# A GAT edge pass in eight streams with one 32-lane score tile, and an own projection with stationary weights, in a four-layer graph network

## The chip, the core and the metric

The program runs on one core of one Trainium2 chip. The metric is the device time of one execution in microseconds (us). The engines are TensorE (PE, its weight loads PEld), VectorE (DVE), ScalarE (ACT), GpSimd (POOL) and SyncE (SP); data moves by DMA queues between HBM and the on-chip memories SBUF (128 partitions) and PSUM (banks of 128 x 512 f32).

## What is computed

Four graph layers with a residual and a layer norm after each, on 12,500 nodes of 128 features and 200,000 edges sorted by target (`dst`). The third layer is the one that the change rewrites:

```python
edge_index = jnp.stack([src, dst])
x = _layernorm(x + L0(x, weight, bias, src, dst, edge_type_8))   # relu(own + segment_max of messages)
x = _layernorm(x + L1(x, edge_index, W, b))                      # relu(segment mean)
x = _layernorm(x + L2(x, W, attn_l, attn_r, bias, src, dst))     # GAT, below
x = _layernorm(x + L3(x, ..., src, dst, edge_type_32, rule_ids)) # relational attention

def L2(feat, W, attn_l, attn_r, bias, src_idx, dst_idx):         # HEADS = 4, F_HEAD = 32
    ft = (feat @ W).reshape(N, HEADS, F_HEAD)
    el = jnp.einsum('nhf,hf->nh', ft, attn_l)
    er = jnp.einsum('nhf,hf->nh', ft, attn_r)
    e = jax.nn.leaky_relu(el[src_idx] + er[dst_idx], negative_slope=0.2)
    m = jax.ops.segment_max(e, dst_idx, num_segments=N)
    a = jnp.exp(e - m[dst_idx])
    s = jax.ops.segment_sum(a, dst_idx, num_segments=N)
    alpha = a / jnp.where(s[dst_idx] > 0, s[dst_idx], 1.0)
    out = jax.ops.segment_sum(ft[src_idx] * alpha[:, :, None], dst_idx, num_segments=N)
    return (out + bias.reshape(1, HEADS, F_HEAD)).reshape(N, HEADS * F_HEAD)
```

The first layer's own projection is `hw[-1] + bias[-1]`, that is x @ weight[8] + bias[8].

## The kernel before

Edges are padded to 200,704, 392 tiles of 512 (T = 4 groups of P = 128), nodes to 12,800, 25 node steps of 512. Eleven phases follow one another with a barrier of all engines between them: a front that builds the first table, the edge pass e0 (maximum), the bounds of the segments (`make_bounds`), node phase n1, e1 (sum), n2, e2 (GAT), n3, e3 (relational scores), n4, e4 (weighted mix) and n5.

An edge pass (`edge_pass`, one function for all kinds) works through the 392 tiles with rings of four buffers. GpSimd gathers 4 x 128 source rows per tile with indirect DMAs (L670). TensorE turns them so that features lie on partitions and edges along the free axis (L690). Segments are contiguous, so VectorE reduces them with running scans along the edges; a `cap` or `keep` mark restarts the scan where a segment begins. TensorE turns the result back (L730), ScalarE evacuates it and stores all rows; the next node phase gathers the last row of each segment.

In e2 the target's score row is needed for every edge. Node phase n2 scatters it into `first_rows` at the first edge of the segment (every other row holds a filler, written beside e1 by SyncE's queue). SyncE loads these rows, TensorE turns them (L701), and VectorE spreads them with a scan (`fill`, L781). Scores come from two products added in PSUM (L711, L712); ScalarE scales a copy (L940), VectorE takes the maximum of both (`leaky`, L796), then runs the maximum (L804), the difference (L830), the weighting of the rows (L839, after ScalarE's copy of the turned rows, L934), and the sums of weights (L847) and rows (L855). The score lines work on all 128 partitions, although the four heads have four different scores: each head's score stands on its 32 partitions.

The order on each engine is written by hand: `run` goes over the tiles with a list of stages and their offsets, for VectorE running maximum 0, weigh -1, difference 0, weight sum -1, fill +2, row sum -1, leaky +1. Engines wait for each other's semaphores; `hold` waits and then passes a mark on.

Node phase n1 (`node_phase`, kind "max") computes per 512 nodes, among other things, the own projection (`own_rows`, L1193 and L1194: per 128 nodes one product and one product with a row of ones for the bias), two turns of the normalised rows (L1174) and the next table's product (L1183).

Of the kernel before, what the change touches and what calls it, by code (L numbers as in the profile page):

```python
# [27 lines left out]
P = 128  # L28
T = 4
# [60 lines left out]
class Kernel:  # L90
# [27 lines left out]
    def sb(self, ctx, name, shape, dt=F32):  # L118
        return ctx.enter_context(self.nc.sbuf_tensor(name, shape, dt))
# [8 lines left out]
def front_phase(K, table0, x_cols):  # L128
# [30 lines left out]
    K.first_rows = K.dram("first_rows", (K.EP + K.NP, P))  # L159
    K.idx0 = K.dram("idx0", (P, NT), I32)  # L160
# [8 lines left out]
    with ExitStack() as t:  # L169
# [4 lines left out]
        right = sb(t, "right", [P, P])  # L174
# [25 lines left out]
        pw2r, pv, pk = pprod[:, 0:P], pprod[:, P:P + HEADS], pprod[:, 2 * P:2 * P + RELS]  # L200
# [12 lines left out]
        LOADS = 16  # L213
# [32 lines left out]
        def _(act):  # L246
# [9 lines left out]
            load(K.b1[:, :], io["b1"].partition_broadcast(P))  # L256
            load(K.w2[:, 0:P], io["w2"])
# [25 lines left out]
            def put_tables(s):  # L283
                if s.n == 10:
# [9 lines left out]
            act.wait_ge(stored, 16 * 5)  # L294

        @block.gpsimd
        def _(pool):
# [1225 lines left out]
```

## Time and profile before

| | us |
|---|---|
| median of 3 runs | 12725.56 (12724.08 to 12725.62) |
| profiled execution | 12719.74 |
| its span | 12717.7 |
| TensorE / VectorE / ScalarE / GpSimd busy | 7704.8 / 8638.0 / 4821.3 / 8841.9 |
| front, e0, bounds | 229, 1975, 7 |
| n1, e1, n2 | 245, 1974, 262 |
| e2, n3 | 2651, 315 |
| e3, n4 | 2542, 272 |
| e4, n5 | 2050, 196 |

The page lists per engine the busy time and the number of instructions, then the granted clock of TensorE in tenths of full speed, the DMA traffic (2542 MB, 200 GB/s on average), and the groups of instructions by line. Busy shares over the whole span mix phases with different limits, so each phase is read by itself. The phases' borders are where the engines stand at a barrier.

### The profile page before, as it was taken

The numbers are of one execution on the slowest core, as the hardware profiler recorded it, in microseconds if no ns is written. First come the engines' busy times: TensorE is split into PE (matmuls) and PEld (weight loads), VectorE is DVE, ScalarE is ACT, GpSimd is POOL, SyncE is SP. The second block draws the span as 40 slices with busy tenths as digits, with TensorE's granted clock in tenths as the row PEclk, the third lists the DMA queues.
The fourth block names the chain that finished last, engine by engine and source line by source line (L and its number), as shares of the span: only waits on it lengthen the run. The fifth ranks groups of instructions, "written<-read, shape, count | busy, mean of one in ns | idle before, by whom it ended". The sixth has DMA issues, their size and how long they took to land. (4 is left out here: it accounts for less than half of the span.)

```text
span 12717.7 us, 176940 instructions
## 1 busy us (share of the span) xinstructions
PE 7704.8 (61%) x32797; PEld 4922.6 (39%) x32797; DVE 8638.0 (68%) x12201; ACT 4821.3 (38%) x9291; POOL 8841.9 (70%) x8654
## 2 busy tenths in 40 slices
PE   7444444733333346666666677888888876666662
PEld 3333333533333334444444433444444424444441
DVE  5545544322222259999999968999999917777767
ACT  0111111211111125555555546666666643333334
POOL 2777777477777778888888865555555567777775
PEclk8555555555555568888888899999999988888886
DMA  8555555466666645555555588888888878989885
GB/s 278 131 132 132 131 132 129 141 185 184 184 185 184 176 124 138 139 138 139 138 139 138 138 282 263 282 281 281 282 281 282 276 278 249 256 254 257 252 249 153
DMA packets 3078227, 2542.02 MB, mean 200 GB/s; under 512 B 556964, under 2 KB 2682664, under 8 KB 3078120
## 3 DMA queue, kind: packets, MB, share of 16 engines
q1 hardware_dynamic: 1617840, 1025.35, 28.8%
q10 hardware_dynamic: 1182168, 941.99, 22.4%
q0 software_dynamic: 278112, 573.54, 18.5%
q8 instruction: 33, 0.54, 0.0%
q14 instruction: 74, 0.61, 0.0%
HBM read 1370.76 MB, written 1168.89 MB: 200 GB/s over the span
## 5 line engine op out<-in xcount | busy, mean ns | idle before, releaser
L670 POOL DMA_INDIRECT e_g<-table,e_ix x6272 | 6576.4, 1049 | 2762.0 <-issue 1804.3
L690 PE MATMUL e_pg<-ident,e_g 128*128 128x128 f32 x7840 | 1714.9, 358 | 3074.4 <-DMA e_g<-table,e_ix 2297.6
L690 PEld LDWEIGHTS e_pg<-ident,e_g 128*128 128x128 f32 x7840 | 1144.0, 180 | 3579.2 <-issue 1839.4
L993 ACT ACTIVATE e_out<-e_po 128x512 f32<-128x512 f32 x1960 | 1160.1, 592 | 3605.7 <-PE e_po L730 3504.9
L670 POOL DMA_INDIRECT e_g<-table_rel,e_ix x1568 | 1479.6, 944 | 560.0 <-issue 450.6
L730 PE MATMUL e_po<-ident,e_o 128*128 128x128 f32 x7840 | 1611.6, 344 | 18.5 <-ACT e_out L996 8.4
L878 DVE TENSOR_TENSOR_SCAN e_o<-e_keepr,e_o,e_pg 128x512 f32<-128x512 bf16 x392 | 501.8, 1280 | 1465.0 <-PE e_pg L690 1465.0
L730 PEld LDWEIGHTS e_po<-ident,e_o 128*128 128x128 f32 x7840 | 1283.8, 184 | 533.0 <-issue 491.8
L878 DVE TENSOR_TENSOR_SCAN e_o<-e_capr,e_o,e_pg 128x512 f32<-128x512 bf16 x392 | 501.7, 1280 | 982.4 <-PE e_pg L690 943.4
L701 PE MATMUL e_pf<-ident,e_first 128*128 128x128 f32 x4704 | 843.6, 309 | 427.5 <-DVE e_spread L781 377.0
L711 PE MATMUL e_ps<-e_gs,left 128*128 128x512 f32 x784 | 513.0, 741 | 900.2 <-DVE e_spread L781 897.8
L781 DVE TENSOR_TENSOR_SCAN e_spread<-e_capr,e_spread,e_pf 128x512 f32<-128x512 bf16 x784 | 991.4, 1265 | 29.1 <-issue 14.6
L701 PEld LDWEIGHTS e_pf<-ident,e_first 128*128 128x128 f32 x4704 | 647.8, 161 | 803.6 <-DVE e_spread L781 477.5
L781 DVE TENSOR_TENSOR_SCAN e_pf<-e_capr,e_pf 128x512 f32<-128x512 bf16 x392 | 506.3, 1292 | 613.4 <-PE e_pf L701 599.2
L983 ACT ACTIVATE e_a<-e_d 128x512 f32<-128x512 f32 x392 | 246.9, 630 | 1410.3 <-DVE e_d L884 1404.2
L724 PE MATMUL e_ps<-e_a,quarter 128*128 128x512 f32 x784 | 553.3, 798 | 24.6 <-ACT e_at L988 23.3
L956 ACT ACTIVATE e_grow<-e_d 128x512 f32<-128x512 f32 x784 | 489.2, 624 | 183.8 <-DVE e_d L830 181.8
L847 DVE TENSOR_TENSOR_SCAN e_ss<-e_grow,e_ss,e_ps 128x512 f32<-128x512 f32 x392 | 501.7, 1280 | 77.5 <-ACT e_ps L965 68.1
L804 DVE TENSOR_TENSOR_SCAN e_mprev<-e_sc,e_mprev,e_capr 128x512 f32<-128x512 f32 x392 | 503.4, 1284 | 30.4 <-DVE e_sc L796 20.0
L818 DVE TENSOR_TENSOR_SCAN e_mprev<-e_ps,e_mprev,e_capr 128x511 f32<-128x511 f32 x392 | 502.1, 1281 | 14.0
L712 PE MATMUL e_ps<-e_spread,ident 128*128 128x512 f32 x784 | 511.6, 742 | 0.0
L940 ACT ACTIVATE e_t<-e_ps 128x512 f32<-128x512 f32 x392 | 234.3, 598 | 727.8 <-PE e_ps L712 727.5
(191 smaller groups left out, 14217.2 us busy)
## 6 DMA issues: line engine op xcount, KB each, us to landing
rows<-e_out ACTq DMA_DIRECT2D x1176, 256.0 KB
e_first<-first_rows SPq DMA_DIRECT2D x1176, 256.0 KB
e_capr<-cap SPq DMA_DIRECT2D x1568, 128.0 KB
rows_rel<-e_out ACTq DMA_DIRECT2D x392, 512.0 KB
rows_gat<-e_out ACTq DMA_DIRECT2D x392, 264.0 KB
table_rel<-n_wide ACTq DMA_DIRECT2D x200, 512.0 KB
e_g<-table,e_ix POOLq DMA_INDIRECT x6272
e_keepr<-keep SPq DMA_DIRECT2D x784, 128.0 KB, 3.8
```

The source lines that it names most:

```text
L670: pool.indirect_dma_start(g[s.k][:, j, :], None, table, bass.IndirectOffsetOnAxis(ix[s.k][:, j:j + 1], 0)).then_inc(s_g[s.k], 16)
L690: ins = pe.transpose(bank[:, j * P:(j + 1) * P], g[s.k][:, j, :], K.ident[:, :])
L701: ins = pe.transpose(pf[s.k % NF][:, j * P:(j + 1) * P], first[s.k][:, j, :], K.ident[:, :])
L711: pe.matmul(bank[:, :], K.left[:, :], gs[s.k][:, :], start=True, stop=False)
L712: pe.matmul(bank[:, :], K.ident[:, :], spread[s.k][:, :], start=False, stop=True).then_inc(scored, 1)
L724: pe.matmul(bank[:, :], K.quarter[:, :], a[s.k][:, :], start=True, stop=True).then_inc(scored, 1)
L730: ins = pe.transpose(po[0][:, j * P:(j + 1) * P], o[s.k][:, j * P:(j + 1) * P], K.ident[:, :])
L781: dve.tensor_tensor_scan(out[:, :], cap[s.k][:, :], pf[s.k % NF][:, :], carry[:, B - 1:B], ALU.min, ALU.max).then_inc(filled, 1)
L804: dve.tensor_tensor_scan(mprev[s.k][:, :], sc[:, B * s.k:B * (s.k + 1)], cap[s.k][:, :], mprev[s.prev][:, B - 1:B], ALU.max, ALU.min).then ...
L818: dve.tensor_tensor_scan(mprev[s.k][:, 1:B], ps[s.k % NS][:, 0:B - 1], cap[s.k][:, 1:B], mprev[s.k][:, 0:1], ALU.max, ALU.min).then_inc(ma ...
L878: dve.tensor_tensor_scan(o[s.k][:, :], mark[s.k][:, :], pg[s.k % NG][:, :], o[s.prev][:, B - 1:B], op0, op1).then_inc(scanned, 1)
L993: ins = act.activation(out[s.k][:, :, 0:P], po[0][:, :].rearrange("p (t f) -> p t f", f=P), ACT.Copy)
```

## The change

**Pass e2** is a function of its own, `gat_pass`. The edges are cut into STREAMS = 8 contiguous pieces of 25,088, and one of 49 steps takes 512 edges of each. The 4 + 4 head scores el and er of a node stand as columns in its row of the gathered table (136 wide). `first_rows` gives way to `first4`, four floats per edge, which the front fills and n2 scatters into. ScalarE collects the el columns of all eight streams, TensorE turns them and the er rows into [32, 512] (8 streams x 4 heads), and VectorE computes fill, leaky, maximum, differences and weight sum once per step on 32 partitions. Per stream TensorE spreads four lanes over 128 partitions with two products against `K.lanes` (weights, and the factor by which a running sum shrinks when the maximum grows), ScalarE evacuates both, and VectorE multiplies the turned rows in PSUM and scans them. Each stream keeps its running row sum in one buffer `o[c]`. Where a node's segment crosses from one stream into the next, its partial results are joined after the last step and its row is written again; for that the bounds stage stores the table `last_idx`.

**Node phase n1** computes the own projection as one product of 512 columns with the weights stationary, ScalarE adds the bias while it evacuates, and four turns bring it back.

The diff, cut to its core:

```diff
+    K.first4 = K.dram("first4", (K.EP + K.NP, HEADS))
...
+                if s.n == 4:
+                    act.wait_ge(chain, 1)
+                    act.dma_start(K.first4[0:EP, :].rearrange("(p a n) h -> p a (n h)", p=P, a=14),
+                                  K.filler[:, 0:EP * HEADS // P // 14].unsqueeze(1)
+                                  .to_broadcast([P, 14, EP * HEADS // P // 14])).then_inc(stored, 16)
...
+        @block.sync
+        def _(sp):
+            sp.wait_ge(lasts, 2)
+            sp.dma_start(K.last_idx.rearrange("(s p) a -> p s a", p=P), nidx[:, :, :]).then_inc(stored, 16)
+            sp.wait_ge(stored, 16)
...
+def gat_pass(K, table, idx, rows_out, dst_lin):
...
+        ix = pair("ix", (P, STREAMS, T), I32)
+        g = pair("g", (P, STREAMS * T, GW))
+        e4 = pair("e4", (P, T, STREAMS, HEADS))
...
+                hold(sp, free, er_turned, done(s, D))
+                far = K.first4[0:K.EP, :].rearrange("(c n p) h -> p c n h", c=STREAMS, p=P)
+                for j in range(T):
+                    sp.dma_start(e4[s.k][:, j, :, :], far[:, :, bass.ds(s.n * T + j, 1), :]
+                                 .rearrange("p c o h -> p c (o h)")).then_inc(s_in[s.k], 16)
+                hold(sp, free, lowered, done(s, D))
+                for h in range(HEADS):
+                    sp.dma_start(cap[s.k][h:LANES:HEADS, :], K.cap.rearrange("(c n) -> c n", c=STREAMS)
+                                 [:, bass.ds(s.n * B, B)]).then_inc(s_in[s.k], 16)
...
+            sp.dma_start(ends[:, :, :],
+                         rows_out[0:K.EP, :].rearrange("(c n) f -> n c f", c=STREAMS)[EC - 1, :, :]
+                         .partition_broadcast(STREAMS)).then_inc(s_ends, 16)
...
+            def gathers(s):
...
+                pool.wait_ge(s_ix[s.k], 16 * (s.turn + 1))
+                for c in range(STREAMS):
+                    b = Slot(s, c)
+                    hold(pool, issued, turned, slots_done(b, 2 * STREAMS))
+                    for j in range(T):
+                        pool.indirect_dma_start(g[s.k][:, c * T + j, :], None, table,
+                                                bass.IndirectOffsetOnAxis(ix[s.k][:, c, j:j + 1], 0)
+                                                ).then_inc(s_g[s.k][c], 16)
...
+            pool.indirect_dma_start(rows_out, bass.IndirectOffsetOnAxis(target[:, 0:1], 0), fixed[:, :],
+                                    None).then_inc(s_fixed, 16)
...
+            def turn_scores(s):
...
+                pe.wait_ge(staged, done(s))
...
+            def front(b):
...
+                pe.wait_ge(s_g[b.k][b.c], 16 * T * (b.s.turn + 1))
+                pe.wait_ge(scanned, slots_done(b, 2))
+                for j in range(T):
+                    ins = pe.transpose(pg[b.parity][:, j * P:(j + 1) * P], g[b.k][:, b.c * T + j, 0:P], K.ident[:, :])
+                ins.then_inc(turned, 1)
+                pe.wait_ge(exped_a, done(b.s))
+                pe.wait_ge(evac_a, slots_done(b, 1))
+                pe.matmul(pa[:, :], K.lanes[:, b.c, :], a[b.k][:, :], start=True, stop=True).then_inc(widened_a, 1)
+                pe.wait_ge(exped_g, done(b.s))
+                pe.wait_ge(evac_g, slots_done(b, 1))
+                pe.matmul(pw[:, :], K.lanes[:, b.c, :], grow[b.k][:, :], start=True, stop=True).then_inc(widened_g, 1)
...
+            def body(s):
+                for c in range(STREAMS):
+                    if c == 5:
+                        turn_scores(Step(s.i, s.raw + 1, D))
+                    front(Slot(s, c))
+                    if c == 0:
+                        turn_small(s)
+                    turn_back(Slot(s, c - 2))
...
+            def scores(s):
...
+                dve.tensor_tensor_scan(sp_[k][:, :], cap[k][:, :], per[0:LANES, :], sp_[p][:, B - 1:B],
+                                       ALU.min, ALU.max).then_inc(filled, 1)
...
+                dve.tensor_tensor(x[k][:, :], pel[0:LANES, :], sp_[k][:, :], ALU.add).then_inc(added, 1)
...
+                dve.scalar_tensor_tensor(sc[k][:, :], x[k][:, :], SLOPE, x[k][:, :], ALU.mult, ALU.max).then_inc(leaked, 1)
...
+                dve.tensor_copy(top[k][:, 0:1], top[p][:, B:B + 1]).then_inc(carried, 1)
...
+                dve.tensor_tensor_scan(top[k][:, 1:B + 1], cap[k][:, :], sc[k][:, :], top[k][:, 0:1],
+                                       ALU.min, ALU.max).then_inc(maxed, 1)
...
+                dve.tensor_tensor(da[k][:, :], sc[k][:, :], top[k][:, 1:B + 1], ALU.subtract).then_inc(diffed_a, 1)
+                dve.tensor_tensor(low[k][:, :], top[k][:, 0:B], cap[k][:, :], ALU.min).then_inc(lowered, 1)
...
+                dve.tensor_tensor(dg[k][:, :], low[k][:, :], top[k][:, 1:B + 1], ALU.subtract).then_inc(diffed_g, 1)
...
+                dve.tensor_tensor_scan(den[k][:, :], grow[k][:, :], a[k][:, :], den[p][:, B - 1:B],
+                                       ALU.mult, ALU.add).then_inc(denned, 1)
...
+                dve.tensor_tensor(pg[b.parity][:, :], pg[b.parity][:, :], ab[b.parity][:, :],
+                                  ALU.mult).then_inc(weighed, 1)
...
+                dve.tensor_tensor_scan(o[b.c][:, :], gb[b.parity][:, :], pg[b.parity][:, :], o[b.c][:, B - 1:B],
+                                       ALU.mult, ALU.add).then_inc(scanned, 1)
...
+            def body(s):
+                for c in range(STREAMS):
+                    weigh(Slot(s, c - 1))
+                    sum_rows(Slot(s, c - 1))
+                    if c == 6:
+                        scores(Step(s.i, s.raw + 1, D))
+                    if c == 7:
+                        sum_weights(Step(s.i, s.raw + 1, D))
...
+            def stage_el(s):
...
+                for c in range(STREAMS):
+                    act.wait_ge(s_g[s.k][c], 16 * T * (s.turn + 1))
+                act.wait_ge(el_turned, done(s, D))
+                act.activation(el[s.k][:, :, :, :], g[s.k][:, :, P:P + HEADS].rearrange("p (c t) h -> p t c h", t=T),
+                               ACT.Copy).then_inc(staged, 1)
...
+                act.activation(ab[b.parity][:, :], pa[:, :], ACT.Copy).then_inc(evac_a, 1)
...
+                act.activation(gb[b.parity][:, :], pw[:, :], ACT.Copy).then_inc(evac_g, 1)
...
+            def body(s):
+                for c in range(STREAMS):
+                    if c == 5:
+                        stage_el(Step(s.i, s.raw + 1, D))
+                    if c == 7:
+                        exps(Step(s.i, s.raw + 1, D))
+                    evacuate(Slot(s, c))
+                    if c == 1:
+                        copy_small(s)
+                    store(Slot(s, c - 2))
+                    put(Slot(s, c - 3))
...
+                    pool.indirect_dma_start(K.first4 if kind == "sum" else K.first_rows, bass.IndirectOffsetOnAxis(K.nidx[:, s.n * T + j, 1:2], 0),
...
+            def own_product(s):
+                pe.wait_ge(s_ld[s.k], 16 * n_ld * (s.turn + 1))
+                pe.wait_ge(own_flipped, done(s, 1))
+                pe.matmul(ownt[:, :], K.w0[:, RELS0 * P:(RELS0 + 1) * P], xin[s.k][:, :],
+                          start=True, stop=True).then_inc(own_made, 1)
...
             def own_rows(s):
-                pe.wait_ge(s_ld[s.k], 16 * n_ld * (s.turn + 1))
+                pe.wait_ge(own_flipped, done(s))
                 pe.wait_ge(owned_used, done(s, 2))
-                at = slice(RELS0 * P, (RELS0 + 1) * P)
                 for j in range(T):
                     q = slice(j * P, (j + 1) * P)
-                    pe.matmul(own[s.k % 2][:, q], xin[s.k][:, q], K.w0[:, at], start=True, stop=False)
-                    ins = pe.matmul(own[s.k % 2][:, q], K.ones[0:1, :], K.b0[0:1, at], start=False, stop=True)
+                    ins = pe.transpose(own[s.k % 2][:, q], own_sb[s.k][:, q], K.ident[:, :])
                 ins.then_inc(owned, 1)
...
-                run_flat(N, R, [(own_rows, 1), (turn, -1), (multiply, -1)])
+                pe.sem_inc(own_made, CREDIT)
+                run_flat(N, R, [(own_product, 2), (turn, -1), (own_rows, 1), (multiply, -1)])
...
+            def flip_own(s):
+                act.wait_ge(own_made, done(s))
+                act.wait_ge(owned, done(s, R))
+                act.activation(own_sb[s.k][:, :], ownt[:, :], ACT.Identity,
+                               bias=K.b0own[:, 0:1]).then_inc(own_flipped, 1)
...
+                run_flat(N, R, [(norm_x, -1), (flip_own, 2), (flip, -1), (root, 0)])
...
-        edge_pass(K, "e2", "gat", table[1], io["src_t"], rows_gat)
...
+        gat_pass(K, table[1], io["src_t"], rows_gat, io["dst"])
```

VectorE in e2, one tile of the loop before (scans stand as SCALAR_TENSOR_TENSOR; `e_mprev` is the running maximum, `e_gs` the rows, `e_ss` the weight sums, `e_o` the row sums, `e_sc` the scores):

```order
L804 SCALAR_TENSOR_TENSOR e_mprev<-e_sc,e_mprev,e_capr 128x512
L839 TENSOR_TENSOR e_gs<-e_a,e_gs 128x512
L830 TENSOR_TENSOR e_d<-e_sc,e_mprev 128x512
L847 SCALAR_TENSOR_TENSOR e_ss<-e_grow,e_ss,e_a 128x512
L781 SCALAR_TENSOR_TENSOR e_spread<-e_capr,e_spread,e_pf 128x512
L855 SCALAR_TENSOR_TENSOR e_o<-e_grow,e_o,e_gs 128x512
L796 TENSOR_TENSOR e_sc<-e_ps,e_t 128x512
```

Each of the seven stands once per tile of 512 edges.

VectorE in e2 now, the score block within a step and the first stream behind it:

```order
L1341 SCALAR_TENSOR_TENSOR e_spread<-e_cap,e_spread,e_per 32x512
L1345 TENSOR_TENSOR e_x<-e_pel,e_spread 32x512
...
L1348 SCALAR_TENSOR_TENSOR e_sc<-e_x 32x512
L1350 COPY e_top<-e_top 32x1
L1353 SCALAR_TENSOR_TENSOR e_top<-e_cap,e_top,e_sc 32x512
L1357 TENSOR_TENSOR e_da<-e_sc,e_top 32x512
L1358 TENSOR_TENSOR e_low<-e_top,e_cap 32x512
L1361 TENSOR_TENSOR e_dg<-e_low,e_top 32x512
...
L1379 TENSOR_TENSOR e_pg<-e_pg,e_ab 128x512
...
L1389 SCALAR_TENSOR_TENSOR e_o<-e_gb,e_o,e_pg 128x512
L1371 SCALAR_TENSOR_TENSOR e_den<-e_grow,e_den,e_a 32x512
```

Seven operations on 128 partitions for 512 edges became two; the other nine serve 8 x 512 edges on 32 partitions.

TensorE in e2, one tile before:

```order
L711 MATMUL e_ps<-e_gs,left 128x512
L712 MATMUL e_ps<-e_spread,ident 128x512
L701 MATMUL e_pf<-ident,e_first 128x128 x4
L690 MATMUL e_pg<-ident,e_g 128x128 x4
L730 MATMUL e_po<-ident,e_o 128x128 x4
L734 MATMUL e_po<-ident,e_ss 128x128 x4
```

The first two make the scores of a tile, the next two turn a later tile, the last two turn an earlier one back.

TensorE in e2 now, where the next step's scores are turned ahead of stream 5 (`e_pel` and `e_per` are the score banks, `e_pa` and `e_pw` the spread weights and factors):

```order
L1271 MATMUL e_pel<-ident,e_el 32x128 x4
L1277 MATMUL e_per<-ident,e_e 32x128 x4
L1298 MATMUL e_pg<-ident,e_g 128x128 x4
L1302 MATMUL e_pa<-e_a,lanes 128x512
L1305 MATMUL e_pw<-e_grow,lanes 128x512
L1314 MATMUL e_po<-ident,e_o 128x128 x4
```

The turn of the scores stands in TensorE's line ahead of stream 5 of the step before, and what stands behind it waits for the landing of the next step's last gather.

TensorE in n1 before (`n1_own` the own projection, `n1_pt` the turned rows, `n1_pm` the products):

```order
L1174 MATMUL n1_pt0<-ident,n1_xn2 128x128 x4
L1183 MATMUL n1_pm0<-w1t,n1_xt2 128x128 x2
L1183 MATMUL n1_pm1<-w1t,n1_xt2 128x128 x2
L1193 MATMUL n1_own1<-w0,n1_xin1 128x128
L1194 MATMUL n1_own1<-b0,ones 128x128
...
L1174 MATMUL n1_pt1<-ident,n1_xn3 128x128 x4
```

The pair of L1193 and L1194 stands four times between two turns.

TensorE in n1 now (`n1_ownt` is the projection with features on partitions):

```order
L1723 MATMUL n1_ownt<-n1_xin1,w0 128x512
L1704 MATMUL n1_pt0<-ident,n1_xn2 128x128 x4
L1731 MATMUL n1_own0<-ident,n1_own_sb0 128x128 x4
L1716 MATMUL n1_pm0<-w1t,n1_xt2 128x128 x4
L1723 MATMUL n1_ownt<-n1_xin2,w0 128x512
```

Four pairs of products became one product of 512 columns, and the turn back stands behind the turn of the normalised rows.

## Rows read from the trace of the kernel before

**Rows 1.** Windows by stage: front, e0, n1, e1, e2, e3; window, then busy times.

```profile
core 0: us, PE busy (x) PEld busy (x) DVE busy (x) ACT busy (x) POOL busy (x), PEclk, DMA share, GB/s
0.00:229.00 229.00, 190.38 (x509) 86.45 (x509) 145.97 (x234) 16.27 (x27) 2.85 (x13) 0.98 0.94 341
229.00:2204.00 1975.00, 912.16 (x4704) 730.97 (x4704) 983.82 (x1571) 234.11 (x392) 1479.58 (x1568) 0.50 0.54 131
2211.00:2456.00 245.00, 216.26 (x700) 160.45 (x700) 106.52 (x450) 59.98 (x151) 94.31 (x100) 0.50 0.48 135
2456.00:4430.00 1974.00, 770.52 (x3136) 614.56 (x3136) 501.89 (x394) 234.17 (x392) 1479.72 (x1568) 0.50 0.66 183
4692.00:7343.00 2651.00, 1723.49 (x7840) 1118.40 (x7840) 2592.80 (x2848) 1528.23 (x3137) 2136.48 (x1568) 0.89 0.53 137
7658.00:10200.00 2542.00, 2064.97 (x9016) 1108.80 (x9016) 2365.39 (x3136) 1696.76 (x3137) 1478.17 (x1566) 0.99 0.88 278
```

**Rows 2.** VectorE's groups by line, 5000 to 7000 us (e2); busy, mean ns, idle before.

```profile
L847 DVE TENSOR_TENSOR_SCAN e_ss<-e_grow,e_ss,e_a 128x512 f32<-128x512 f32 x300 | 384.2, 1281 | 0.0
L804 DVE TENSOR_TENSOR_SCAN e_mprev<-e_sc,e_mprev,e_capr 128x512 f32<-128x512 f32 x299 | 383.9, 1284 | 23.7 <-DVE e_sc L796 15.8
L855 DVE TENSOR_TENSOR_SCAN e_o<-e_grow,e_o,e_gs 128x512 f32<-128x512 f32 x299 | 377.9, 1264 | 0.0
...
L830 DVE TENSOR_TENSOR e_d<-e_sc,e_mprev 128x512 f32<-128x512 f32 x299 | 205.1, 686 | 0.0
L839 DVE TENSOR_TENSOR e_gs<-e_a,e_gs 128x512 f32<-128x512 f32 x299 | 201.0, 672 | 0.0
```

**Rows 3.** GpSimd's gathers in e1 (2800:4200), e2 (5000:7000) and e3 (8000:10000).

```profile
L670 POOL DMA_INDIRECT e_g<-table,e_ix x1122 | 1058.9, 944 | 342.0 <-issue 331.3 <-DMA e_ix<-in_src_t 10.7
...
L670 POOL DMA_INDIRECT e_g<-table,e_ix x1196 | 1636.4, 1368 | 364.4 <-issue 358.0 <-DMA e_ix<-in_src_t 6.4
...
L670 POOL DMA_INDIRECT e_g<-table,e_ix x1248 | 1178.4, 944 | 821.8 <-DMA e_ix<-in_src_t 485.6 <-issue 336.2
```

**Rows 4.** Timeline of e2, GpSimd: start, duration, operation, wait before it.

```profile
6011.63 1.93 POOL L670 DMA_INDIRECT e_g<-table,e_ix  x1 [0.30 <-issue]
```

**Rows 5.** Timeline of n1, TensorE: from one turn to the next.

```profile
2427.62 1.11 PE L1174 MATMUL n_pt<-ident,n_xn 128*128 128x128 f32 x4
...
2429.42 2.07 PE L1183 MATMUL n_pm<-w1t,n_xt 128*128 128x128 f32 x8 [0.69 <-ACT n_xt L1418]
...
2436.91 1.11 PE L1174 MATMUL n_pt<-ident,n_xn 128*128 128x128 f32 x4
```

**Rows 6.** Timeline of e2, TensorE and ScalarE, two places 14 us apart.

```profile
6006.08 1.02 PE L712 MATMUL e_ps<-e_spread,ident 128*128 128x512 f32 x2
...
6006.94 0.60 PE L701 MATMUL e_pf<-ident,e_first 128*128 128x128 f32 x4
...
6007.38 0.60 PE L690 MATMUL e_pg<-ident,e_g 128*128 128x128 f32 x4
...
6008.15 0.60 ACT L934 ACTIVATE e_gs<-e_pg 128x512 f32<-128x512 f32 x1 [0.41 <-PE e_pg L690]
...
6020.25 1.91 PE L712 MATMUL e_ps<-e_spread,ident 128*128 128x512 f32 x2
...
6021.96 1.06 PE L701 MATMUL e_pf<-ident,e_first 128*128 128x128 f32 x4
...
6022.81 1.06 PE L690 MATMUL e_pg<-ident,e_g 128*128 128x128 f32 x4
```

**Rows 7.** Timeline of e2, GpSimd: the stage's first gather.

```profile
4700.94 0.97 POOL L670 DMA_INDIRECT e_g<-table,e_ix  x1 [14.54 <-DMA e_ix<-in_src_t]
```

**Rows 8.** Timeline of the bounds stage, VectorE: its last operation.

```profile
2209.31 0.27 DVE L516 TENSOR_TENSOR nidx<-b_shift_if,b_node_f 128x100 int32<-128x100 f32 x1
```

**Rows 9.** DMA queues, 600:2000 (e0) and 2800:4200 (e1): packets, MB, share of 16 engines.

```profile
q1 hardware_dynamic: 80745, 37.40, 12.3%
...
q1 hardware_dynamic: 121049, 110.86, 27.1%
```

More of the change, by code:

```diff
@@ L142, in front_phase @@
     K.b0 = sb(c, "b0", [P, (RELS0 + 1) * P])
+    K.b0own = sb(c, "b0own", [P, 1])
     K.w1t = sb(c, "w1t", [P, P])
     K.b1 = sb(c, "b1", [P, P])
-    K.w2 = sb(c, "w2", [P, 2 * P])
-    K.left = sb(c, "left", [P, P])
+    K.w2 = sb(c, "w2", [P, P + 2 * HEADS])
+    K.lanes = sb(c, "lanes", [STREAMS * HEADS, STREAMS, P])
     K.b2 = sb(c, "b2", [P, P])
@@ L256, in _ @@
             load(K.b1[:, :], io["b1"].partition_broadcast(P))
+            load(K.b0own[:, :], io["b0"][RELS0:RELS0 + 1, :].rearrange("r f -> f r"))
             load(K.w2[:, 0:P], io["w2"])
@@ L313, in _ @@
                                pattern=[[0, HEADS], [-1, RELS]], channel_multiplier=1).then_inc(masks, 1)
+            pool.memset(K.lanes[:, :, :], 0.0).then_inc(masks, 1)
+            pool.wait_ge(masks, 8)
+            pool.affine_select(out=K.lanes[:, :, :].rearrange("q c (h f) -> q c h f", h=HEADS),
+                               in_=K.lanes[:, :, :].rearrange("q c (h f) -> q c h f", h=HEADS),
+                               compare_op=ALU.not_equal, fill=1.0, base=0,
+                               pattern=[[HEADS, STREAMS], [1, HEADS], [0, P // HEADS]],
+                               channel_multiplier=-1).then_inc(masks, 1)
             pool.wait_ge(ids_in, 16)
@@ L1024, in _, with __init__, slots_done @@
                     act.wait_ge(s_wide[k], 16 * (NB // RING))
+STREAMS = 8
+LANES = STREAMS * HEADS
+GW = P + 2 * HEADS
+class Slot:
+    def __init__(self, s, c):
+        whole = c // STREAMS
+        self.c = c % STREAMS
+        self.s = Step(s.i, s.raw + whole, 2)
+        self.k = self.s.k
+        self.q = STREAMS * self.s.n + self.c
+        self.parity = self.c % 2
+        self.four = self.c % 4
+        self.uses4 = 2 * self.s.n + self.c // 4
+def slots_done(b, back=0):
+    return b.q + (2 * STREAMS + 1 - back)
@@ L1351, in make @@
                 dve.wait_ge(product, done(s))
+                if kind == "max":
+                    dve.tensor_tensor(h[s.k][:, :, :], pm[s.k % 2][:, :].rearrange("p (t c) -> p t c", t=T),
+                                      K.b1[:, :].unsqueeze(1).to_broadcast([P, T, P]), ALU.add).then_inc(made, 1)
+                    return
                 for q in range(2):
@@ L1354, in make @@
                     here = h[s.k][:, 2 * q:2 * q + 2, :]
-                    if kind == "max":
-                        ins = dve.tensor_tensor(here, bank, K.b1[:, :].unsqueeze(1).to_broadcast([P, 2, P]), ALU.add)
-                    elif kind == "sum":
+                    if kind == "sum":
                         ins = dve.tensor_copy(here, bank)
```

385 lines of the change are left out of this document (364 added, 21 removed).

## The prediction, made before the changed kernel was run

> **What bounds the kernel now.** I read the stages first, then the stage with most time. The windows by stage [rows 1] cut the span of 12717.7 us; of the edge passes the GAT pass, e2, is the longest at 2651 us. In it VectorE is busy 2593 us, while the two passes with little work per edge, e0 and e1, take 1975 and 1974 us with VectorE at a half and a quarter. So e2 pays 6.7 us for a tile of 512 edges where e0 and e1 pay 5.0, and the difference, 1.7 us x 392 tiles, is about the most that can leave e2 while the gathers stay as they are.
>
> VectorE's groups in 2000 us of e2 [rows 2] show what fills it: per tile four scans (1.26 to 1.28 us) and three elementwise operations (0.67 to 0.69), seven groups of which five stand there, next to no idle time before any. Sum 7.1 us, one tile every 6.6 because neighbours overlap by some 0.07. VectorE is the bound of e2.
>
> The floor under e0 and e1 is GpSimd. In 1400 us of e1 [rows 3] its 1122 gathers are busy 1058.9 us and idle 342.0, "issue" for nearly all of it: one gather each 1.249 us, back to back, 40.0 us for the 32 gathers of eight tiles. In e3 they also last 0.944 us, though VectorE is 93% busy there; in e2 1.368. The operations differ in one thing: in e3 the large ones read an operand from PSUM (L824 and L834 read e_ps, L788 e_pg), in e2 five of seven read two from SBUF (L804, L839, L830, L847, L855; together 5.2 us per tile). A gather of 1.93 us [rows 4] lies on such a scan. So GpSimd loses (1.673 - 1.249) x 4 = 1.7 us per tile in e2, where 1.673 is (1636.4 + 364.4) / 1196.
>
> n1 is bound by TensorE: from turn to turn 9.29 us [rows 5], with products between; its granted clock is 0.50, that is 1.2 GHz [rows 1].
>
> **The change, e2.** A tile becomes one of eight streams, and a step handles eight tiles. Per stream VectorE keeps one product (L839's size, 0.67) and one scan (L855's, 1.26) [rows 2]. The score operations run on 32 partitions, once per step: three scans, five elementwise, one tiny copy. At the price of 128 partitions, an upper bound, that is 6.7 us. VectorE: 8 x 1.93 + 6.7 = 22 us per step against 53 now.
>
> TensorE per stream: four transposes in, two products of 512 columns that spread 32 lanes over 128 partitions, four transposes out. Rows of e2 at the higher clock [rows 6]: from product L712 to the next transposes 0.86 us, four transposes 0.44. That is 0.44 + 0.9 + 0.9 + 0.44 = 2.7 us, and 8 x 2.7 + 2 (scores, small turns) = 24 us per step. ScalarE: two evacuations of 0.60 [rows 6] and a store, 2 us per stream, under that.
>
> GpSimd: 32 gathers, 40.0 us, unless VectorE holds them. Six operations per step read two SBUF operands (leaky, running maximum, three differences or minima, weight sum): 0.69 x 4 + 1.28 x 2 = 5.3 us, as much as one tile has now, so I take what one tile loses now, 1.7 us. Bounds: 0, and 5.3 (each such operation holds a gather to its end). The products and row sums of the streams read pg from PSUM and should cost nothing, as in e3. **Step 41.7 us, 49 steps, 2043 us.**
>
> What hides the arithmetic: the chain from the landing of a step's last gather (ScalarE's L1480 waits for all eight streams; TensorE's L1271 behind it holds stream 5 of the step before) to the next such wait. Sizes as above: copy and eight transposes 1.4; stream 5 through TensorE, ScalarE, VectorE to 5.5; score block to the first difference 4.9, exponential 0.6, so 11.0; second difference and exponential 12.3; evacuation of stream 7 behind them on ScalarE, then VectorE's streams 6 and 7 and the weight sum to 16.7; five more streams at ScalarE's and TensorE's pace, 28.5 us. That is 13 under 41.7, and GpSimd fills the other half of the pair meanwhile: when TensorE stops ahead of stream 5, streams 0 to 4 have already given their buffers back, 25 us of gathers. If TensorE runs at 1.2 GHz, as it does in e2 some 14 us after those rows, a product costs 1.7 us and four transposes 0.85 [rows 6]: 5.1 per stream, 8 x 5.1 + 1.7 + some 4 for small turns and gaps = 46.5 per step, and the cover is gone.
>
> Ends of e2. The first gather starts at 4700.94 [rows 7], 9 us into the stage; two index gathers come ahead of it, 2.5 us. After the last gather: 28.5 + three streams 8 + last store 3 + some 6 at the low clock + landing 2 = 47 us. The join of the streams (a load, small gathers, a scatter, about twenty dependent small operations) 13 us, an estimate from 0.27 us per small operation [rows 8] and about 2 us per transfer. e2: 11 + 2043 + 47 + 13 = 2114 against 2651: **-537 us** (-620 with no held gathers, -361 with 5.3).
>
> Smaller loads: per step four DMAs read 4096 pieces of 16 bytes. SyncE's queue in 1400 us of e0 [rows 9] holds 80745 packets (per tile 128 of 16 bytes, 128 of 1 KB, 32 of semaphores) in 12.3% of 16 engines, 9.8 us of engine time per tile; in e1 128 of 2 KB come on top and cost 12 us, 0.09 each. A small piece costs between 0 and 9.8/160 = 0.061 us; with half of the 2 KB price for 1 KB it is 0.027, which I take: 4096 / 16 x 0.027 = 7 us of 41.7, beside gathers and stores, hidden. At 0.061 it is 16 us, still hidden.
>
> Here a rule speaks against the change. The Trainium skill, "DMA: Bandwidth & Descriptors", Specifications, says a transfer runs at line rate only from 512 bytes on, and that below it the engine reads, modifies and writes. By that rule the 16-byte pieces would be dear, as rival 4 has it; no row here separates them well enough to show it.
>
> On the held gathers the rows show GpSimd the loser: they lengthen in e2 [rows 3] while L847 keeps 1281 ns [rows 2]. The Trainium skill, "SBUF — State Buffer", Who interferes with whom, calls it an exclusive lock between an operation with two SBUF inputs and GpSimd's reads, the second to issue blocked until the first ends. By that rule the loss could reach the bound of 5.3 us, as in rival 2.
>
> **n1.** Eight products, K = 128 and K = 1 in turn, become one of 512 columns and four transposes, and ScalarE takes bias and evacuation. At 1.2 GHz TensorE has turn 0.9, transposes 0.9, product 1.8 [rows 6], multiply 2.07 [rows 5]: 5.7 us. GpSimd's four gathers give a floor of 5.0 [rows 3]; 6.5 if the flips are not covered. 24 periods x (9.29 - 5.7) = **-86 us** (-103 to -67).
>
> **Additions on the path.** The bounds stage gets a store of 12800 pieces of 8 bytes and waits for it: 12800 / 16 x 0.027 + 2 = **+24 us** (2 to 51); what now ends it is the L516 operation [rows 8]. In the front the new fill writes 3.2 MB where DMA is 94% busy at 341 GB/s [rows 1]: 0 to 9, I take **+7**. n2 keeps eight indirect DMAs per tile on GpSimd: nothing. e0, e1, e3 and e4 are untouched.
>
> **Sum.** -537 - 86 + 24 + 7 = -592. The profiled execution took 12719.7 us, 5.9 under the median of 12725.6; 12719.7 - 592 = 12,128, and with those 5.9 some 12,134. I say 12,130.
>
> **Rivals.** (1) *TensorE's clock stays at 1.2 GHz in e2.* For it: e0, e1 and n1 ran there throughout, n1 with TensorE 88% busy [rows 1], and half of the new columns use 32 rows. Against: e2 had 0.89 with a similar share of work. Step 46.5: 12,130 + 49 x 4.8 = 12,365. (2) *Every two-SBUF operation holds a gather to its end*: 49 x 3.6 = 176 more, 12,306. For it the gather of 1.93 us, against it that 5.2 us of such operations per tile now cost 1.7. (3) *Slower than before: gathers and arithmetic take turns.* Place: GpSimd's wait for TensorE's turn of the same stream two steps back (L1245). If it found no stream given back while TensorE stands at L1271, a step would be 41.7 + 28.5 = 70 us and the whole 13,520. It decides from 41.7 + 592/49 = 53.8 us per step on. Against: five streams are free by the order of the code. (4) *Small pieces bind*: at 0.1 us each 25.6 us per step beside the 22 that transfers take in 40 us of e0 (54% [rows 1]), step 47, and the bounds store 82: 12,450. Against: the 0.061 bound. (5) *e2 does not gain because something other than VectorE bounds it*: GpSimd is as full as VectorE in e2, 2000 us of 2000 [rows 3]. If the lengthening does not go with the operands' place, e2 stays near 2651 and 12,665 results.
>
> **Chances.** Forecast 0.67, (1) 0.12, (2) 0.10, (3) 0.04, (4) 0.03, (5) 0.04. Range: -620 - 103 + 2 + 0 gives 12,005 at the low end; the high end takes in (1) and (2): 12,005 to 12,370. Faster by over 0.2% (25 us, about what a measurement of this kernel tells from no change) 0.95; within it 0.01; slower 0.04.
>
> **What would show it.** Right: in e2 gathers back to back, each near 1.3 us with its pause; ScalarE's L1480 waiting for the gathers; VectorE about half busy; e2 near 2114, n1 near 160, the bounds stage near 31. Wrong: L1247 waiting for TensorE, a granted clock near 0.5 in e2 with TensorE full, gathers still at 1.37, or a step of 50 us and more.

## The result and the profile after

The changed kernel takes 12446.8 us (median of 4 runs, 12443.0 to 12463.6) against 12725.6 before: 0.9785 of the time, 95% interval 0.977 to 0.980, that is 279 us less. The forecast was 12,130, the range ended at 12,370. The profiled execution took 12443.0 us with a span of 12441.3.

| stage | before, us | after, us | forecast of the difference | measured |
|---|---|---|---|---|
| front | 229 | 231 | +7 | +2 |
| bounds | 7 | 38 | +24 | +31 |
| n1 | 245 | 144 | -86 | -101 |
| n2 | 262 | 266 | 0 | +4 |
| e2 | 2651 | 2427 | -537 | -224 |
| n3 | 315 | 320 | 0 | +5 |

The result is 317 us above the forecast. e2 alone is 313 above its own (2427 where 2114 was forecast); the misses of the other stages, of 15 us at most, nearly cancel. The windows by stage of the changed kernel answer to [rows 1]; columns are the window, its length, busy time of PE, PEld, DVE, ACT and POOL with counts, TensorE's granted clock, the DMA share and GB/s. A granted clock of 0.50 is 1.2 GHz throughout, 1.00 would be 2.4 GHz, and a value between is a mix of the two. The rows are the bounds stage, n1, n2 and e2.

```profile
2206.00:2244.00 38.00, 1.15 (x4) 0.93 (x4) 3.99 (x17) 0.00 (x0) 0.22 (x1) 0.50 1.12 3
2244.00:2388.00 144.00, 95.72 (x450) 61.92 (x450) 105.12 (x425) 77.54 (x176) 94.38 (x100) 0.82 0.80 229
...
4364.00:4630.00 266.00, 82.41 (x300) 64.41 (x300) 108.67 (x450) 61.23 (x150) 193.34 (x200) 0.50 0.37 101
4630.00:7057.00 2427.00, 2213.66 (x5488) 1122.12 (x5488) 1115.98 (x1272) 832.09 (x1767) 1530.85 (x1576) 0.53 0.41 92
```

Read the last row first. VectorE fell from 2593 to 1116 us of work, as planned, and GpSimd is busy 1531 of 2427. TensorE is busy 2214 of 2427, at a granted clock of 0.53 where e2 had 0.89 before: nearly all of the pass runs at 1.2 GHz. In n1 it is the other way round: 0.50 before, 0.82 after.

The waits in 1900 us of e2 (engine, operation, what it waited for; total us, times, longest) and the groups of the gathers and of the two lane products (busy, mean ns, idle before them) say who is late:

```profile
ACT e_ab L1508 <- PE e_pa L1302: 703.5, 305, 4.8
DVE e_pg L1379 <- ACT e_ab L1508: 700.8, 234, 5.8
...
POOL e_g L1247 <- PE e_pg L1298: 318.8, 208, 4.2
...
PE e_pel L1271 <- ACT e_el L1480: 55.1, 40, 1.4
PE e_pg L1298 <- DVE e_o L1389: 54.5, 14, 4.0
```

```profile
L1247 POOL DMA_INDIRECT e_g<-table,e_ix x1273 | 1242.3, 976 | 657.8 <-issue 339.0 <-PE e_pg L1298 318.8
L1302 PE MATMUL e_pa<-e_a,lanes 32*128 32x512 f32 x637 | 620.5, 1072 | 0.0
L1305 PE MATMUL e_pw<-e_grow,lanes 32*128 32x512 f32 x638 | 571.6, 994 | 0.0
```

ScalarE and VectorE wait for the lane product, GpSimd waits for TensorE's turn of a buffer (the mark of a miss that the prediction named: L1247 waiting for TensorE, a clock near 0.5 with TensorE full). TensorE itself waits 110 us in 1900. A gather lasts 976 ns where it had 1368 [rows 3]. All this points to TensorE as the bound of e2, and the runs below test it. Its timeline shows one stream, from product to product, with no gap:

```profile
5492.92 1.06 PE L1298 MATMUL e_pg<-ident,e_g 128*128 128x128 f32 x4
5493.91 2.07 PE L1302 MATMUL e_pa<-e_a,lanes 32*128 32x512 f32 x2
5495.78 1.91 PE L1305 MATMUL e_pw<-e_grow,lanes 32*128 32x512 f32 x2
5497.62 1.12 PE L1314 MATMUL e_po<-ident,e_o 128*128 128x128 f32 x4
5498.53 1.06 PE L1298 MATMUL e_pg<-ident,e_g 128*128 128x128 f32 x4
```

From 5492.92 to 5498.53 are 5.61 us. Eight streams are 44.9, and with the small turns and the turn of the scores the step is 47.6 us (the turn of the scores, L1271, starts first at 4677.41 and last at 6962.09, with 48 steps between).

The clock does rise, for some 12 us in every third step, and where it rises and falls tells something. TensorE and the waits around one such place:

```profile
5291.15 1.03 PE L1271 MATMUL e_pel<-ident,e_el 128*32 128x128 f32 x4 [1.42 <-ACT e_el L1480]
5291.98 1.06 PE L1277 MATMUL e_per<-ident,e_e 128*32 128x128 f32 x4
5292.83 1.06 PE L1298 MATMUL e_pg<-ident,e_g 128*128 128x128 f32 x4
5293.82 1.17 PE L1302 MATMUL e_pa<-e_a,lanes 32*128 32x512 f32 x2
...
5301.66 0.66 PE L1314 MATMUL e_po<-ident,e_o 128*128 128x128 f32 x4
...
5306.25 1.12 PE L1298 MATMUL e_pg<-ident,e_g 128*128 128x128 f32 x4 [3.93 <-DVE e_o L1389]
...
5307.29 2.07 PE L1302 MATMUL e_pa<-e_a,lanes 32*128 32x512 f32 x2
```

It rises behind the one place of a step where twelve transposes of 128 rows stand in a row with no lane product between (1.17 us for the pair of records that took 2.07 before). Three streams on, TensorE has overtaken VectorE, which is in the score block. TensorE waits 3.93 us for a row sum and comes back at 1.2 GHz. Then it stays there for 130 us, though it is hardly ever idle. Why two of three steps pass without a rise, the timeline does not tell.

That gave the theories for the runs. **A**: products of 32 rows let the clock stay low. **B**: the waits for VectorE bring it down and the rows have nothing to do with it. **C**: the clock is not what bounds the step; the chain through the score block is.

### The profile page after: what moved, and what is told of

It reads as the page before. It is cut to its first block and busy times, and to the rows that moved or that the text cites. A ratio compares the mean times of both kernels' runs of the same rounds, so it can differ in the third digit from the quotient of the medians.

```text
span 12441.3 us, 162062 instructions
## 1 busy us (share of the span) xinstructions
PE 8047.4 (65%) x30195; PEld 4820.8 (39%) x30195; DVE 7148.1 (57%) x10600; ACT 4141.3 (33%) x7946; POOL 8236.9 (66%) x8664
## 5 line engine op out<-in xcount | busy, mean ns | idle before, releaser
L695 POOL DMA_INDIRECT e_g<-table,e_ix x4704 | 4438.2, 943 | 2252.2 <-issue 1332.0
L715 PE MATMUL e_pg<-ident,e_g 128*128 128x128 f32 x6272 | 1454.3, 374 | 3057.8 <-DMA e_g<-table,e_ix 2295.3
L1247 POOL DMA_INDIRECT e_g<-table,e_ix x1568 | 1526.8, 974 | 771.5 <-issue 422.2
L755 PE MATMUL e_po<-ident,e_o 128*128 128x128 f32 x6272 | 1357.7, 358 | 9.5 <-ACT e_out L1024 5.7
L726 PE MATMUL e_pf<-ident,e_first 128*128 128x128 f32 x3136 | 565.1, 309 | 398.4 <-DVE e_spread L806 371.6
L1379 DVE TENSOR_TENSOR e_pg<-e_pg,e_ab 128x512 f32<-128x512 f32 x392 | 271.4, 692 | 891.8 <-ACT e_ab L1508 875.1
L1302 PE MATMUL e_pa<-e_a,lanes 32*128 32x512 f32 x784 | 767.2, 1077 | 4.7 <-ACT e_a L1490 4.7
L1305 PE MATMUL e_pw<-e_grow,lanes 32*128 32x512 f32 x784 | 705.6, 999 | 0.0
L1389 DVE TENSOR_TENSOR_SCAN e_o<-e_gb,e_o,e_pg 128x512 f32<-128x512 f32 x392 | 501.7, 1280 | 336.1 <-ACT e_gb L1511 318.6
L726 PEld LDWEIGHTS e_pf<-ident,e_first 128*128 128x128 f32 x3136 | 410.8, 158 | 490.6 <-DVE e_spread L806 477.0
L1508 ACT ACTIVATE e_ab<-e_pa 128x512 f32<-128x512 f32 x392 | 233.6, 596 | 865.7 <-PE e_pa L1302 865.7
```

The costliest lines, as they stand in the source:

```text
L695: pool.indirect_dma_start(g[s.k][:, j, :], None, table, bass.IndirectOffsetOnAxis(ix[s.k][:, j:j + 1], 0)).then_inc(s_g[s.k], 16)
L715: ins = pe.transpose(bank[:, j * P:(j + 1) * P], g[s.k][:, j, :], K.ident[:, :])
L726: ins = pe.transpose(pf[s.k % NF][:, j * P:(j + 1) * P], first[s.k][:, j, :], K.ident[:, :])
L755: ins = pe.transpose(po[0][:, j * P:(j + 1) * P], o[s.k][:, j * P:(j + 1) * P], K.ident[:, :])
L1247: pool.indirect_dma_start(g[s.k][:, c * T + j, :], None, table, bass.IndirectOffsetOnAxis(ix[s.k][:, c, j:j + 1], 0)).then_inc(s_g[s.k][c] ...
L1302: pe.matmul(pa[:, :], K.lanes[:, b.c, :], a[b.k][:, :], start=True, stop=True).then_inc(widened_a, 1)
```

## The experiments

**The lane products on 128 rows.** The weights and factors stand in tiles of 128 partitions, of which rows 32 to 127 hold zeros.

```diff
-    K.lanes = sb(c, "lanes", [STREAMS * HEADS, STREAMS, P])
+    K.lanes = sb(c, "lanes", [P, STREAMS, P])
...
-        a, grow = pair("a", (LANES, B)), pair("grow", (LANES, B))
+        a, grow = pair("a", (P, B)), pair("grow", (P, B))
...
+            for x_ in (*a, *grow):
+                dve.memset(x_[:, :], 0.0)
...
-                act.activation(a[k][:, :], da[k][:, :], ACT.Exp).then_inc(exped_a, 1)
+                act.activation(a[k][0:LANES, :], da[k][:, :], ACT.Exp).then_inc(exped_a, 1)
```

> The changed kernel with the two lane products on all 128 rows: the weights and factors stand in tiles of 128 partitions whose rows 32 to 127 are zero, K.lanes likewise. Same number of products, same columns, same duration at either clock. Theory A (products of 32 rows let the clock stay at 1.2 GHz): in the changed kernel TensorE is busy 2214 of 2427 us in e2 at a granted clock of 0.53, and the clock rises only behind a row of twelve transposes; with 128 rows the granted clock of e2 goes to 0.8 or more, a step from 47.6 us to the gathers' 41 to 43, e2 from 2427 to some 2130 to 2200, the whole to 12,150 to 12,220. Rival B (the clock falls because of the 3.8 us waits for VectorE and stays low whatever the rows): granted clock 0.5 to 0.6, the whole 12,430 to 12,460. Rival C (the clock rises but TensorE then stands at L1298 waiting for VectorE's score block and the step stays): clock over 0.8 and a step over 45 us, the whole over 12,320.

Measured: 12097.5 us, 0.9511 of before (0.9495 to 0.9527). Windows of e2 and of a middle stretch, then the gathers' group, and TensorE's timeline around one score block:

```profile
4627.00:6708.00 2081.00, 1417.02 (x5488) 851.24 (x5488) 1117.87 (x1276) 793.29 (x1767) 1527.83 (x1576) 0.78 0.49 108
...
5000.00:6500.00 1500.00, 1076.09 (x4107) 647.17 (x4106) 830.38 (x919) 592.03 (x1319) 1142.95 (x1172) 0.79 0.50 112
```

```profile
L1247 POOL DMA_INDIRECT e_g<-table,e_ix x1172 | 1143.2, 975 | 357.2 <-issue 354.4 <-PE e_pg L1298 2.7
```

```profile
5505.31 1.12 PE L1298 MATMUL e_pg<-ident,e_g 128*128 128x128 f32 x4 [4.71 <-DVE e_o L1389]
5506.22 1.92 PE L1302 MATMUL e_pa<-e_a,lanes 128*128 128x512 f32 x2
5507.93 1.91 PE L1305 MATMUL e_pw<-e_grow,lanes 128*128 128x512 f32 x2
...
5512.52 1.92 PE L1302 MATMUL e_pa<-e_a,lanes 128*128 128x512 f32 x2
5514.23 1.20 PE L1305 MATMUL e_pw<-e_grow,lanes 128*128 128x512 f32 x2
...
5516.14 1.02 PE L1302 MATMUL e_pa<-e_a,lanes 128*128 128x512 f32 x2
...
5530.48 1.03 PE L1271 MATMUL e_pel<-ident,e_el 128*32 128x128 f32 x4 [6.84 <-ACT e_el L1482]
...
5533.02 1.91 PE L1302 MATMUL e_pa<-e_a,lanes 128*128 128x512 f32 x2
...
5536.62 1.02 PE L1302 MATMUL e_pa<-e_a,lanes 128*128 128x512 f32 x2
```

There are as many products as before, and at the low clock one takes 1.71 us from start to start (5506.22 to 5507.93) where one on 32 rows took 1.87. The clock still falls behind waits (4.71 and 6.84 us), so half of B is right, but now it comes back among the lane products of the next streams (1.20 and 1.02 us for a pair of records). The granted clock is 0.78, the step 40.9 us (L1271 from 4673.73 to 6638.35 in 48 steps), and GpSimd waits 2.7 us for TensorE in 1500 where it was 318.8 in 1900. A holds in its direction; B's and C's numbers miss by over 220 us. A's own numbers were too cautious for the time (12,097 where 12,150 to 12,220 was expected) and a little high for the clock (0.78 where 0.8 or more was). The shorter products alone do not explain it: by the start-to-start times at the low clock eight streams would still need about 42 us (estimate: 0.85 + 1.71 + 1.71 + 0.91 each), more than the whole step of 40.9. The added rows hold zeros and cost no time of their own.

**64 rows instead of 128.** The same edit with tiles of 64 partitions.

> As rows128, with 64 rows in the lane products instead of 128 (rows 32 to 63 are zero). If the clock follows how many rows the products use by degrees, the granted clock of e2 lies between the 0.53 of 32 rows and the 0.78 of 128, and the whole between 12,097 and 12,447, nearer to the low end since the gathers' 40 us per step are a floor: 12,100 to 12,300. If only products over all rows do it, it stays at 0.53 and 12,447 within 10.

Measured: 12444.0 us, 0.9784 (0.9768 to 0.9800), the time of the changed kernel. e2 in windows:

```profile
4629.00:7050.00 2421.00, 2193.62 (x5488) 1101.69 (x5488) 1117.72 (x1276) 830.83 (x1767) 1519.90 (x1576) 0.54 0.39 93
```

"By degrees" was wrong: 64 rows do in this pass what 32 do.

**Less TensorE work at the low clock.** Weights, factors and K.lanes stand in bf16, on 32 rows. This rounds the weights and makes each product one record in the trace instead of two.

```diff
-    K.lanes = sb(c, "lanes", [STREAMS * HEADS, STREAMS, P])
+    K.lanes = sb(c, "lanes", [STREAMS * HEADS, STREAMS, P], BF16)
...
-        a, grow = pair("a", (LANES, B)), pair("grow", (LANES, B))
+        a, grow = pair("a", (LANES, B), BF16), pair("grow", (LANES, B), BF16)
```

> The changed kernel with weights, factors and K.lanes in bf16 (so the weights are rounded), 32 rows as they are: each lane product then takes one pass instead of the f32 passes, by the rows of the changed kernel 1.87 us at 1.2 GHz to about 0.5. Theory (TensorE's own time per stream bounds e2): 5.6 us per stream become about 2.9 even at 1.2 GHz, the step falls to the gathers' 41 to 42 us and the whole to 12,120 to 12,180. Rival C (the chain through the score block and VectorE bounds the step): the step stays over 45 us, the whole over 12,320.

Measured: 12092.7 us, 0.9509 (0.9493 to 0.9525), below the 12,120 to 12,180 expected. e2 in windows, and TensorE over one stream:

```profile
4627.00:6708.00 2081.00, 1206.37 (x4704) 726.00 (x4704) 1111.27 (x1272) 782.17 (x1768) 1527.54 (x1579) 0.53 0.49 108
```

```profile
5508.35 1.06 PE L1298 MATMUL e_pg<-ident,e_g 128*128 128x128 f32 x4
5509.34 0.60 PE L1302 MATMUL e_pa<-e_a,lanes 32*128 32x512 bf16 x1
5509.74 0.63 PE L1305 MATMUL e_pw<-e_grow,lanes 32*128 32x512 bf16 x1
...
5511.22 1.06 PE L1298 MATMUL e_pg<-ident,e_g 128*128 128x128 f32 x4
```

The clock stays at 0.53, a stream takes 2.87 us where it took 5.61, and e2 takes 2081 us, as with 128 rows. So the low clock is no loss by itself: it cost 346 us (2427 - 2081) because f32 lane products at that clock make TensorE's step, 47.6 us, longer than the gathers' 40.0. The two ways out, a faster clock and shorter products, end at the same floor. C is out.

**The rows in n1, on the kernel before.** Only the bias product is changed, from one row to 128 that add up to the same bias.

```diff
-                    ins = pe.matmul(own[s.k % 2][:, q], K.ones[0:1, :], K.b0[0:1, at], start=False, stop=True)
+                    ins = pe.matmul(own[s.k % 2][:, q], K.share[:, :], K.b0[:, at], start=False, stop=True)
```

(`K.share` is filled with 1/128.)

> The kernel before with one edit: in n1 the bias product that had one row has 128 (a tile of 1/128 against the bias rows, same sum). Same number of instructions and columns. Theory A (few rows let the clock stay low): n1's granted clock, 0.50 before, rises, the period of 9.29 us falls towards the gathers' floor of 5.0 us, n1 from 245 to 150 to 190 us, the whole from 12,726 to 12,630 to 12,670. Rival B (the rows do not matter): n1 stays at 245 and the whole at 12,726 within 10.

Measured: 12619.0 us against 12720.1 of the kernel before, 0.9920 (0.9903 to 0.9936). n1, in windows, and one bias product:

```profile
2211.00:2355.00 144.00, 96.46 (x700) 85.10 (x700) 106.87 (x450) 62.56 (x151) 94.35 (x100) 0.91 0.80 229
```

```profile
2290.08 0.39 PE L1196 MATMUL n_own<-b,share 128*128 128x128 f32 x2
```

TensorE has as many instructions as before (700), and n1 takes 144 us instead of 245 (150 to 190 expected). The rewritten n1 of the change reaches the same, and this edit removes no work. The clock went from 0.50 to 0.91, and GpSimd's gathers, 1.25 us from start to start without a gap, are the floor. So theory A holds in a second stage.

**The GAT pass alone.** The changed kernel with n1's own projection as it was.

> The changed kernel with n1's own projection as before the change (four pairs of products with 128 rows and with one row). Theory: the two parts add up; n1 goes back from 144 us to 245 at a granted clock of 0.50, and the whole to 12,447 + 101 = 12,548, which leaves 178 us for the GAT pass with its bounds store. Rival: part of the 101 us in n1 came from something else in the change (the clock that n1 hands on, the store in the bounds stage), and the whole differs from 12,548 by over 15.

Measured: 12541.5 us, 0.9856 (0.9840 to 0.9873), 6.5 from the 12,548 expected. n1, in windows:

```profile
2241.00:2484.00 243.00, 216.28 (x700) 160.51 (x700) 104.97 (x425) 59.85 (x151) 94.31 (x100) 0.50 0.48 136
```

The parts add up: n1's part is worth 12541.5 - 12446.8 = 95 us by medians and 243 - 144 = 99 by the windows, the GAT pass with its bounds store 12719.2 - 12541.5 = 178 against the kernel before in the same runs.

**The bounds store, moved.** In the changed kernel the store of `last_idx` has the chip to itself: issue at 2211.69, n1's first gather at 2244.76.

```profile
2211.69 0.38 SPq L500 DMA_DIRECT2D last_idx<-nidx  x1
2244.76 0.94 POOL L1678 DMA_INDIRECT n_rows<-rows,nidx  x1 [37.81 <-DVEq L1910]
...
2391.30 0.94 POOL L695 DMA_INDIRECT e_g<-table,e_ix  x1 [21.99 <-DMA e_ix<-in_src_t]
```

First it was issued at the head of e1's loads and waited for at e1's end:

```diff
-            sp.dma_start(K.last_idx.rearrange("(s p) a -> p s a", p=P), nidx[:, :, :]).then_inc(stored, 16)
-            sp.wait_ge(stored, 16)
...
+            if kind == "sum":
+                sp.dma_start(K.last_idx.rearrange("(s p) a -> p s a", p=P), K.nidx[:, :, :]).then_inc(s_clear, 16)
```

> The changed kernel with the store of last_idx taken out of the bounds stage, where nothing else runs, and issued ahead of e1's loads on SyncE's queue; e1 waits for it at its end. Theory: the bounds stage falls from 38 us to about 5 to 7 and the small pieces of 8 bytes move beside e1's gathers for nothing: the whole 12,447 - 31 = 12,416. Rival: the 12,800 small pieces hold up e1's loads ahead of its first gather, and the same 31 us come back at e1's start: 12,447.

Measured: 12441.4 us, 0.9779 (0.9762 to 0.9795), no different from the 0.9785 of the changed kernel. n1's first gather and e1's:

```profile
2212.14 0.94 POOL L1678 DMA_INDIRECT n_rows<-rows,nidx  x1 [6.68 <-DVEq L1910]
```

```profile
2384.72 0.94 POOL L695 DMA_INDIRECT e_g<-table,e_ix  x1 [48.04 <-DMA e_ix<-in_src_t]
```

SyncE's queue at e1's start, the store and the index loads behind it:

```profile
2355.45 0.36 SPq L683 DMA_DIRECT2D last_idx<-nidx  x1
2355.93 21.92 SPq L651 DMA_DIRECT2D e_ix<-in_src_t  x2
```

n1 begins 32.6 us earlier, and e1's first gather waits 48.0 us for its indices where it waited 22.0: the index loads stand behind the store in SyncE's queue, and issuing them takes 21.92 us. The rival was right: 26 us came back at once. Then, with the 128 rows, the store was cut into 25 pieces among n2's loads:

```diff
+            def lasts(s):
+                at = slice(s.n * T, (s.n + 1) * T)
+                sp.dma_start(K.last_idx.rearrange("(s p) a -> p s a", p=P)[:, at, :],
+                             K.nidx[:, at, :]).then_inc(s_lasts, 16)
```

> rows128 with the store of last_idx taken out of the bounds stage and cut into 25 pieces, one per step of n2, beside its loads. In late_store the 31 us came back ahead of e1's first gather, whose index load stood behind the store in the same queue; here each piece is 512 small writes, 1.2 us of queue time by the bounds stage's 31 us for 12,800, in steps of 10 us that GpSimd's scatters set. Theory: the 31 us are gone for good: 12,097 - 31 = 12,066. Rival: n2's loads behind the pieces come later and the time returns there: 12,097.

Measured: 12066.6 us, 0.9484 (0.9468 to 0.9500). e1's first gather:

```profile
2363.68 0.94 POOL L693 DMA_INDIRECT e_g<-table,e_ix  x1 [24.17 <-DMA e_ix<-in_src_t]
```

The 31 us are gone by the medians (12,097.5 to 12,066.6). In the two traces n2's first gather starts 24.1 us earlier than with 128 rows alone (4337.20 against 4361.34) and e2's first gather 24.1 as well (4607.78 against 4631.9), so the pieces cost n2 nothing; the other 7 us of the medians are within the spread of the runs, some 12 us. This version beats both kernels: 653 us under the kernel before in the same runs, 380 under the changed one by medians.

## Why the prediction was wrong

**The step that failed** is TensorE's term in e2: "rows of e2 at the higher clock", 2.7 us per stream and 24 per step. The stream took 5.61 us, the step 47.6 instead of 41.7: 48 x 5.9 = 283 of the 313 us that e2 missed. The rest is the end of the pass, 95 us from the last turn of scores to the next stage where 60 were taken, less 5 at its start. All of that end ran at 1.2 GHz; with the 128 rows it took 70.

**Rival 1 happened**, which had a chance of 0.12. Its two arguments were weighed wrongly. "Against: e2 had 0.89 with a similar share of work" compared busy time; the work differed in the rows, since every product of e2 before used 128, as those in [rows 6] do. "For it: ... n1 with TensorE 88% busy" was the row that decided: n1 was the stage before that mixed products of few rows with full ones, and the run on its bias product shows that this alone kept it at 1.2 GHz. The clause "half of the new columns use 32 rows" stood there too; with it and n1 the chance of 0.12 was too low.

**The range** missed because rival 1 was priced at 12,365 by a step of 46.5. The step was 47.6 (1.1 x 48 = 53 us) and the end of the pass 95 us where 60 were taken (35). Streams are 5.61 us, not 5.1, since the 1.7 and 0.85 were read from products and transposes that all use 128 rows [rows 6]. On 32 rows the two lane products take 1.87 and 1.84 us from start to start at the same clock, and the four transposes ahead of them 0.99. Small turns and gaps were 2.7, not 5.7; the time that the rise in every third step saves is counted in that.

**Right, as far as it goes:** with the clock given back by the 128 rows, the gathers bound the pass as the forecast described: step 40.9 against 41.7, e2 2081 against 2114, the whole 12,097 against 12,130. VectorE lost 57% of its work in e2, and the cover of the arithmetic by the gathers holds. TensorE's term was still too small: it is busy 29 us per step (1417 / 49), not 24, since the granted clock is 0.78 and not 1, but under 40 that costs nothing.

**Held gathers.** 1.7 us per step were taken; 976 - 944 ns over 32 gathers are 1.0, and with 128 rows (975) the same. Rival 2 (5.3) is out. By the Trainium skill, "SBUF — State Buffer", Who interferes with whom, each of the six operations with two SBUF inputs could have blocked GpSimd to its end; the runs stay near the low end of that, 1.0 of 5.3 us.

**n1.** It gave -101 instead of -86, for a reason other than the one given, so that its nearness is luck. The term was worked out at 1.2 GHz with 5.7 us per step; in fact the pairs with one row were gone, the clock rose to 0.82, and the gathers' 5.0 became the bound.

**Small pieces.** The bounds stage took 31 us more. All of it put on the pieces is 31 x 16 / 12800 = 0.039 us per piece, where 0.027 (and 2 us besides) were taken and 0.061 was the bound. The 16-byte loads of e2 are hidden: the DMA share there is 0.41, and with 128 rows (0.49) GpSimd waits for almost nothing but its own issue. So the rule on small transfers that spoke against the change, from the Trainium skill's "DMA: Bandwidth & Descriptors", Specifications, did not decide here; the store's price showed where GpSimd had to wait for it, in the bounds stage and at e1's start. Rivals 3 to 5 did not happen.

**What stays open:** which number of rows between 64 and 128 lets the clock rise, and whether zeros in other places would do as well; neither was tried. That the 3.93 us wait brings the clock down, and that the twelve transposes bring it up, is read from the timeline; no run took either away alone.

## What to carry to other kernels

Before a product is narrowed to a few rows, look in the trace for a stage that already mixes such products with full ones and read its granted clock; price TensorE at that clock, with the stage's own product times. If TensorE then becomes the bound, try filling the rows with zeros: here it cost no time on the engine and gave back 349 us. When a small store is moved off a barrier, ask what is queued behind it: here, at the head of a queue, it delayed the first load of the next stage by 26 us, and in 25 pieces beside n2 it cost nothing.

## What the runs showed of the chip that was not expected

TensorE busy 2214 of 2427 us stayed at 1.2 GHz with lane products of 32 rows, and of 64 rows (2194 of 2421), while with 128 rows, of which 96 are zero, it ran at a granted clock of 0.78 and was busy only 1417 of 2081 us. A lane product on 32 or 64 rows also took longer at the same clock, 1.87 us from start to start against 1.71. The Trainium skill, "TensorE: Matmul & The Clock Gate", Part 1: The HAM clock gate, says that the gate follows how busy TensorE has been; these rows differ, since the busier kernels had the lower clock, and the measurement decides: in these stages the rows of the products made the difference. In n1 one row instead of 128 in four of the eight products of the own projection did the same, 0.50 against 0.91. Full rows alone are not enough: e0 and e1, whose products all use 128 rows, ran at 0.50 with TensorE busy 912 and 771 us of 1975 and 1974 [rows 1].
